# One mask product per chunk of attention scores, with the masks of S and T side by side

**Profile.** The page is one execution under the profiler, slowest core; times in us unless marked ns, Lnnn a source line. Parts: engine busy times, 40 slices in busy tenths (PEclk is TensorE's granted clock), DMA queues, the critical chain, the costliest instruction groups (busy, mean ns, idle before and its releaser), DMA issues.

```text
span 161.8 us, 6618 instructions
## 1 busy us (share of the span) xinstructions
PE 152.2 (94%) x2830; PEld 111.0 (69%) x2830; DVE 104.7 (65%) x261; ACT 96.5 (60%) x206; POOL 28.9 (18%) x49
## 2 busy tenths in 40 slices
PE   6989999999888999999999999999999998899991
PEld 2468788776758788788878878787887666443330
DVE  0064444578878676686777768678776359867641
ACT  3237777757575565485467548556654764696650
POOL 6002555532355901001001010010010000000000
PEclk9999999999999999999999999999999999999999
DMA  4889677897776652343335423432000000000033
GB/s 153 264 255 310 133 219 235 246 319 212 208 163 210 197 166 67 105 133 116 109 83 150 120 51 136 129 91 91 4 6 6 1 5 4 0 0 4 13 121 127
DMA packets 12272, 20.07 MB, mean 124 GB/s; under 512 B 1924, under 2 KB 9348, under 8 KB 11172
## 3 DMA queue, kind: packets, MB, share of 16 engines
q1 hardware_dynamic: 11956, 18.41, 38.7%
q10 hardware_dynamic: 288, 1.25, 2.6%
HBM read 15.33 MB, written 4.19 MB: 121 GB/s over the span
## 4 chain that ended last, share of the span: by engine, by line
PE 78%; DVE 7%; DMA 6%; ACT 2%; SPq 2%; issue 2%; POOL 1%
PE bank L794 19%; PE bank L847 13%; PE bank L785 10%; PE bank L718 5%; PE bank L955 4%; PE bank L739 4%; PE bank L729 4%; DMA QS<-mrows 3%; PE bank L884 3%; PE bank L968 3%; PE bank L977 2%; PE bank L758 2%; PE bank L872 2%; DMA wexp<-in_wexp_dram 2%; DVE mx L575 2%; PE bank L749 2%
## 5 line engine op out<-in xcount | busy, mean ns | idle before, releaser
L575 DVE TENSOR_REDUCE mx<-bank 128x2 f32<-128x384 f32 (+2 forms) x112 | 54.9, 532 | 21.6 <-PE bank L794 21.6
L459 ACT ACTIVATE PB<-bank 128x512 f32<-128x512 f32 x80 | 46.2, 603 | 36.0 <-PE bank L794 35.6
L785 PE MATMUL bank<-cb 128*64 128x256 bf16 (+1 forms) x320 | 42.2, 260 | 2.1 <-DVE mx L575 1.3
L794 PE MATMUL bank<-KS,QS 78*64 78x128 bf16 (+3 forms) x512 | 31.1, 233 | 0.0
L794 PE MATMUL bank<-QS,KS 80*64 80x128 bf16 (+3 forms) x512 | 30.8, 232 | 0.0
L785 PEld LDWEIGHTS bank<-cb 128*64 128x64 bf16 x320 | 17.9, 108 | 11.9 <-issue 7.1
L847 PE MATMUL bank<-PB,vaug 64*32 64x192 f32 (+3 forms) x1024 | 23.6, 301 | 0.2 <-ACT PB L459 0.2
L794 PEld LDWEIGHTS bank<-QS,KS 80*64 80x64 bf16 x512 | 21.9, 110 | 0.0
L794 PEld LDWEIGHTS bank<-KS,QS 78*64 78x64 bf16 x512 | 21.9, 110 | 0.0
L847 PEld LDWEIGHTS bank<-PB,vaug 64*32 64x32 f32 x1024 | 17.4, 106 | 5.7 <-issue 3.7
L527 DVE SCALAR_TENSOR_TENSOR silu_up<-bank,wexp,sig_up 128x256 f32<-128x256 f32 x16 | 7.0, 478 | 12.5 <-ACT sig_up L385 12.5
(11 more groups left out here) (86 smaller groups left out, 186.5 us busy)
## 6 DMA issues: line engine op xcount, KB each, us to landing
KS<-stage_qk SPq DMA_DIRECT2D x7, 576.0 KB
QS<-stage_qk SPq DMA_DIRECT2D x21, 192.0 KB
stage_qk<-parts SPq DMA_DIRECT2D x8, 384.0 KB, 6.2
wexp<-in_wexp_dram SPq DMA_DIRECT2D x7, 386.5 KB, 4.1
out_dram<-Y SPq DMA_DIRECT2D x3, 256.0 KB, 2.5
pf<-in_pf_dram ACTq DMA_DIRECT2D x1, 711.0 KB, 7.1
KS<-stage_qk SPq DMA_DIRECT2D x2, 288.0 KB
QS<-stage_qk SPq DMA_DIRECT2D x6, 96.0 KB
```

Of the source, the lines that this page charges most:

```text
L459: nc.scalar.activation(PB[at % RING][:, :], src[:, :], ACT.Exp).then_inc(exp_done, 1)
L575: last = nc.vector.tensor_reduce(mx[i % 2][:, h, js.start:js.stop, blk], src[:, :, col:col + width], AX.X, ALU.max)
L785: nc.tensor.matmul(view[f * BLK:(f + 1) * BLK, :, d0:d1].rearrange("p j (w s) -> p j w s", w=wide), ident_b[:, f * BLK:(f + 1) * BLK], mas ...
L794: last = nc.tensor.matmul(view[f * BLK:(f + 1) * BLK, n, col:col + width], stationary[0:rows, head, blk * BLK:(blk + 1) * BLK], moving[0:r ...
```

**Timings so far.**

| what | value |
|---|---|
| time, median of 3 runs | 165.69 us (164.99 to 168.22) |
| time of the profiled execution | 163.91 us |
| its span in the profile | 161.8 us |
| TensorE matmul busy | 152.2 us (94%), 2830 instructions |
| TensorE weight load busy | 111.0 us (69%) |
| VectorE busy | 104.7 us (65%) |
| ScalarE busy | 96.5 us (60%) |
| mask products (L785) busy | 42.2 us, 320 instructions |
| score products (L794) busy | 61.9 us, 1024 instructions |
| products with the values (L847) busy | 23.6 us, 1024 instructions |

**Reference program.**

```python
# fwd (heads 0 to 7) and bwd (heads 8 to 15); neg is -1e9
fwd = slopes * jnp.tril(rel) + jnp.triu(neg, 1)
bwd = slopes * jnp.triu(-rel) + jnp.tril(neg, -1)
bias = jnp.concatenate([fwd, bwd], axis=0)
...
scores = jnp.einsum('bhqd,bhkd->bhqk', q, k) * (1.0 / np.sqrt(hd)) + bias[None]
attn = jax.nn.softmax(scores, axis=-1)
out = jnp.einsum('bhqk,bhkd->bhqd', attn, v)
...
x = x + attention(expert_ffn(x, cond_8))
x = x + low_rank_ffn(base_and_lora(x, cond_8))
```

**Modification.** The two mask products of a chunk become one of 64 rows and 128 outputs, whose weights are an identity of 64 twice side by side (`twice_b`). The S masks use rows 0 to 63, the T masks rows 64 to 127. The mask is issued apart from the scores: in the loop over the first seven images the order of a pair is S mask, T mask, S scores, T scores. Each mask keeps the wait that its chunk had for its bank.

```diff
-        cb = sb("cb", [128, 128 + 2 * BLK], bf16)
+        cb = sb("cb", [128, 256 + 2 * BLK], bf16)
         ident_b, mask_up, mask_lo = cb[:, 0:128], cb[:, 128:128 + BLK], cb[:, 128 + BLK:128 + 2 * BLK]
+        twice_b = cb[:, 128 + 2 * BLK:256 + 2 * BLK]
...
-                for f in range(2):
-                    nc.tensor.matmul(view[f * BLK:(f + 1) * BLK, :, d0:d1].rearrange("p j (w s) -> p j w s", w=wide),
-                                     ident_b[:, f * BLK:(f + 1) * BLK],
-                                     mask.rearrange("p (j w s) -> p j w s", j=1, w=1)
-                                     .broadcast_to([128, len(js), wide, BLK]),
-                                     start=True, stop=False, skip_group_check=True)
+                rows = slice(half * BLK, (half + 1) * BLK)
+                nc.tensor.matmul(view[:, :, d0:d1].rearrange("p j (w s) -> p j w s", w=wide), twice_b[rows, :],
+                                 mask[rows, :].rearrange("p (j w s) -> p j w s", j=1, w=1)
+                                 .broadcast_to([BLK, len(js), wide, BLK]),
+                                 start=True, stop=False, skip_group_check=True)
...
+            def s_mask(at):
+
+                if at == 0:
+                    pe.wait_ge(cb_in, 16)
+                if at >= 2:
+                    pe.wait_ge(max_done, at - 1)
+                masks(S_ps[at % 2], at % DIR_CH, at % CH < DIR_CH, 0)
...
+            def t_mask(i, n):
+
+                free = CH * i + n - 1
+                if i == B - 1 and n >= 2:
+                    free = free - 1 if n > 2 else 0
+                if free >= 1:
+                    pe.wait_ge(exp_done, free)
+                masks(t_bank(i, n), n % DIR_CH, n >= DIR_CH, 1)
...
             for i in range(B - 1):
                 for n in range(CH):
-                    if LEAD + CH * i + n < CH * B:
-                        s_chunk(LEAD + CH * i + n)
-                    t_chunk(i, n)
+                    ahead = LEAD + CH * i + n
+                    if ahead < CH * B:
+                        s_mask(ahead)
+                    t_mask(i, n)
+                    if ahead < CH * B:
+                        s_scores(ahead)
+                    t_scores(i, n)
...
-                         np.where(col < row, neg, f32(0))], axis=1).astype(bf)
+                         np.where(col < row, neg, f32(0)), np.tile(np.eye(BLK, dtype=f32), (2, 2))],
+                        axis=1).astype(bf)
```

More of the change, by code:

```diff
@@ L775, in fold_base, with masks @@
                                  start=True, stop=True).then_inc(g_done, 1)
-            def scores(ps, stationary, moving, rows, h, c, low):
+            def masks(ps, c, low, half):
                 js = pairs_of(c)
@@ L783, in scores @@
                 wide = (d1 - d0) // BLK
-                for f in range(2):
-                    nc.tensor.matmul(view[f * BLK:(f + 1) * BLK, :, d0:d1].rearrange("p j (w s) -> p j w s", w=wide),
-                                     ident_b[:, f * BLK:(f + 1) * BLK],
-                                     mask.rearrange("p (j w s) -> p j w s", j=1, w=1)
-                                     .broadcast_to([128, len(js), wide, BLK]),
-                                     start=True, stop=False, skip_group_check=True)
+                rows = slice(half * BLK, (half + 1) * BLK)
[3 more added lines that the diff above has]
+                                 start=True, stop=False, skip_group_check=True)
+            def scores(ps, stationary, moving, rows, h, c, low):
+                js = pairs_of(c)
+                view = ps[:, :].rearrange("p (j s) -> p j s", j=len(js))
                 for n, j in enumerate(js):
@@ L798, in scores, with s_scores @@
                 return last
-            def s_chunk(at):
+            def s_mask(at):
[4 more added lines that the diff above has]
+                masks(S_ps[at % 2], at % DIR_CH, at % CH < DIR_CH, 0)
+            def s_scores(at):
                 i, n = at // CH, at % CH
@@ L803, in s_chunk @@
                 if at == 0:
-                    pe.wait_ge(cb_in, 16)
                     pe.wait_ge(first_in, LOADS * 16)
@@ L809, in s_chunk @@
                     pe.wait_ge(const_in[i], 2 * 16)
-                if at >= 2:
-                    pe.wait_ge(max_done, at - 1)
                 scores(S_ps[at % 2], QS[i % SETS], KS[i % SETS], R_MAXROW, h, c, h == 0).then_inc(s_done, 1)
+            def s_chunk(at):
+                s_mask(at)
+                s_scores(at)
             def s_early(k, c):
@@ L817, in s_early, with t_bank, t_scores, t_chunk @@
                     s_chunk(SLOTS * (k - S0_AT) + c)
-            def t_chunk(i, n):
+            def t_bank(i, n):
+                return last_ps[n % 3] if i == B - 1 and n >= 2 else T_ps[n % 2]
+            def t_mask(i, n):
[5 more added lines that the diff above has]
+                masks(t_bank(i, n), n % DIR_CH, n >= DIR_CH, 1)
+            def t_scores(i, n):
                 h, c = n // DIR_CH, n % DIR_CH
[L821 to L824, removed]
                 if c == 0:
                     pe.wait_ge(mrow_in[h], 32 * (i + 1))
-                if free >= 1:
-                    pe.wait_ge(exp_done, free)
-                scores(ps, KS[i % SETS], QS[i % SETS], R_ALL, h, c, h == 1).then_inc(t_done, 1)
+                scores(t_bank(i, n), KS[i % SETS], QS[i % SETS], R_ALL, h, c, h == 1).then_inc(t_done, 1)
+            def t_chunk(i, n):
+                t_mask(i, n)
+                t_scores(i, n)
             def pv(i, h):
```

**After the run.** Run time went up by 3.3%.

The kernel takes 172.95 us (median of 4 runs, 171.27 to 174.89) where the kernel before takes 166.42 us (median of 4, 164.99 to 168.22): slower, by a ratio of 1.0332 with a 95% interval of 1.0167 to 1.0496, so that slower is clear and more than 2% slower is not. The ratio is that of 171.27 and 171.62 us after to 164.99, 165.69 and 167.15 us before, 5.5 us apart in their means. The profiled execution took 171.27 us with a span of 169.4 us (before: 163.91 and 161.8), both at full clock.

The account below looks back on a forecast made before the run. The prediction took TensorE to bound the loop over the first seven images. From 165.7 us it took 4.9 for hidden masks and added 10.1 for shape changes, 1.5 for lone chunks and 1 for slower starts: 173.4 us, range 167 to 181.

Parts of the forecast that it names:

- TensorE bounds the loop: Loop over the first seven images: from 60 to 115 us the chain of waits is TensorE's alone, some 11.3 us an image.
- One product of 128 outputs in place of two of 64 saves nothing, since those two already ran side by side: A chunk's mask products: two already share the column halves, holding 0.11 us (256 columns) or 0.06 (128); merging them saves nothing.
- Hiding the smaller mask saves 0.70 us an image: Pairs in the loop: S mask beside T mask hides 0.06 us in eight pairs, 0.11 in two; 4.9 us over seven images.
- 112 changes at 0.09 us, 10.1 us: Loop pairs: entering and leaving the mask shape adds 16 changes of array shape an image, 0.09 us each, 10.1 us in all.
- Slower starts, perhaps 1 us: Products after a change of array shape start slower, adding perhaps 1 us in all.
- Lone chunks, 1.5 us on the path: Twelve early S chunks and ten of the last image: some 30 changes, 2.7 us, of which 1.5 count on the path.
- The T mask's wait for its exponential rarely binds, with TensorE slower: Pairs: the T mask, now ahead of the S scores, waits for its exponential, 0.60 us; with TensorE slower this rarely binds.
- the prediction's case for a free change, 161.8 us: Changing between 128*64 and 64*128 costs nothing; 3.9 of 4.9 us are kept, about 161.8 us; faster by over 2%: chance 0.14.
- The sum: Whole kernel: 165.7 - 4.9 + 10.1 + 1.5 + 1 = 173.4 us; slower by over 2%: chance 0.70.

**Why the prediction was right.**

The main cause of the measured 172.95 us is the change of TensorE's array shape between the masks (64 rows by 128 outputs) and the scores (80 rows by 64 outputs). Each change costs 0.10 us of engine time, or 0.107 with the slower start behind it, on an engine that the loop over the images waits for throughout. The loop got 16 such changes an image more and by columns hides 0.70 us in return, so that an image takes 12.33 us in place of 11.32.

Three kernels show it. With the new order kept but the masks back in the shape of the scores, the kernel took 165.42 us, near the kernel before. With the new shape kept but the old order, which has four changes in a pair in place of two, an image took 15.20 us at full clock, and 36 changes more than before divide that to 0.108 us each. With masks of 64 rows and 64 outputs in the new order, an image took 12.50 us: a difference in rows alone is a change too. The Trainium skill, "TensorEngine Tiling (Array Packing)", Key Properties, says that changing the tiling mode, not just the tile, drains the TensorE. The runs agree that a price is due at each change, with 0.10 us, and that using another tile of the same mode has none (the second mask of a pair, on the other row half, adds nothing to the 0.21 us that one mask alone holds).

The trace shows one thing more at a change: the weights are not loaded ahead. Before, the weight load of a pair's first mask starts 0.09 us ahead of the mask (85.43 and 85.52 us); after, it starts with it (89.11 and 89.12), as the first weight load does at each change into or out of a mask that was read in the loop (62 to 129 us). Whether the 0.10 us is the array running empty, or the weight load that is no longer hidden, no run tells apart.

Point by point:

- *TensorE bounds the loop.* Right: the chain of waits after is 89% TensorE, in the loop from 62 to 129 us TensorE alone, and the holds came through to the end. From the last values product to the end both kernels take 22.1 us, so nothing was given back later.
- *One product of 128 outputs in place of two of 64 saves nothing, since those two already ran side by side.* Right: in the kernel before two products of 256 columns hold the engine 0.11 us, and in the changed kernel one of 256 columns holds 0.21, the change of shape among it.
- *Hiding the smaller mask saves 0.70 us an image.* Right in size: with the new masks one after the other, in the old order, they hold 3.76 us an image, side by side 2.12; less ten changes of 0.10 us between the two orders that leaves 0.64 us hidden.
- *112 changes at 0.09 us, 10.1 us.* The mechanism and the count were right; the size was a little low, 0.10 us, or 11.2 us. The 0.09 had been read from two places in the kernel before where other shapes meet, and that was enough to price a change of shape that the kernel did not have yet.
- *Slower starts, perhaps 1 us.* Right: the S scores after a mask hold 0.24 or 0.25 us in place of 0.22 or 0.23, 0.23 us an image more. Less 0.09 us that the masks of the kernel before already paid behind its own four changes (0.13 us in place of 0.11), that is 0.14 us an image, or 1.0 us.
- *Lone chunks, 1.5 us on the path.* Slightly low, and two lone T chunks of image 6 had not been counted: the first pair starts 1.25 us later and the last image takes 0.56 us more, 1.8 us. With the old masks put back in these chunks alone, the kernel took 169.74 us, in place of 171.27, in the one run that can be compared; the six early chunks that could be compared took their old time, and so did the last image.
- *The T mask's wait for its exponential rarely binds, with TensorE slower.* Right: in the changed kernel the maximum and the exponential end ahead of the masks that wait for them, by 0.21 and 0.08 us in the pair read. With the new order but the old masks, where TensorE is faster, these two waits cost 0.35 us an image. Had the change of shape been free, they would have taken about half of the 0.70 us or more, an estimate from that kernel; the prediction's case for a free change, 161.8 us, allowed 1 us in all where some 2.4 us (seven images) were due.
- *The sum.* The terms came to +7.7 us on 165.69. The spans of the two profiled executions differ by 7.6 us: 1.25 us up to the first pair, -0.07 from there to the first values of the first image, 5.85 over six images and 0.56 in the last image. The runs behind the ratio of 1.0332 differ by 5.5 us in their means, and the ratio's interval is some 2.8 to 8.2 us. That the sum meets the spans to 0.1 us is luck in part. Seven images at 1.01 us would be 7.1 us, and the trace has 5.8 (5.85 - 0.07): the first image lost next to nothing, chiefly since the kernel before sat idle in it for 0.49 us for the transfer of its row maxima and 0.26 us for VectorE, and the changed kernel did not. The prediction did not count this, and it offset the changes and lone chunks that were sized too low.

**What to carry to other kernels.**

Before packing small products into another tile of TensorE's array, count how often the shape (rows by outputs) will change in the stream, where 78, 80 and 128 rows count as the same here, and price each change from the trace: take a place where two shapes already meet, and subtract the columns' own time from the start-to-start time. By these prices a packing should pay where many products of one shape stand together, though no run here tried it; here it hid 0.06 to 0.11 us per pair and paid two changes of 0.10, in most pairs both of them new. Products that take turns with others, like these masks, do better in the shape of those others, even if half of the rows then multiply by zeros.

**What the runs showed that was not expected.**

Rows alone make a shape: between 80 rows by 64 outputs and 64 rows by 64 outputs the change costs the same as to 64 by 128 (0.23 against 0.21 us of hold for a pair's masks). Yet not every difference in rows does: masks of 128 rows by 64 outputs ahead of scores of 78 or 80 rows hold 0.11 us for 256 columns and 0.06 for 128, the columns' time alone, and with the old masks in the new order, S scores of 78 rows ahead of T scores of 80 hold 0.22 us, as they did ahead of a mask.

The clock fell in two of the profiled executions. In the one with the lone chunks as before (windows; the granted clock is the third number from the end):

```profile
44.00:48.00 4.00, 2.42 (x36) 1.61 (x31) 3.21 (x8) 0.99 (x2) 0.36 (x1) 1.00 0.76 214
48.00:52.00 4.00, 3.12 (x43) 2.08 (x43) 3.10 (x7) 2.26 (x5) 3.02 (x3) 1.00 0.67 177
52.00:56.00 4.00, 2.98 (x36) 1.77 (x36) 1.12 (x5) 1.71 (x3) 1.19 (x3) 0.57 0.67 198
56.00:60.00 4.00, 4.00 (x43) 2.64 (x41) 2.51 (x6) 1.72 (x4) 3.77 (x9) 0.50 0.56 169
```

TensorE was busy 2.42 of 4 us and 3.12 of 4 us, then waited 1.54 us for the row maxima's transfer, and was granted half its clock (0.50, the level of 1.2 GHz) while it was busy all of the time. The pairs there took 1.32 us (53.59 to 54.91) in place of 0.78. That the waits brought the clock down is not shown: in the kernel with the new shape in the old order, TensorE was busy throughout at full clock, and the clock fell all the same:

```profile
77.00:87.20 10.20, 10.20 (x182) 6.14 (x182) 6.49 (x16) 5.06 (x11) 0.00 (x0) 1.00 0.33 94
87.30:94.00 6.70, 6.70 (x97) 3.48 (x95) 2.18 (x6) 2.06 (x4) 0.00 (x0) 0.50 0.24 70
```

What brings it down stays open here. The image at full clock is therefore the steadier measure of a change.
